# Gated cross-attention with a low-rank weight: W laid out transposed, its low-rank part added by VectorE in SBUF

**Profile.** How to read it: one execution, slowest core, us unless ns; L and a number is a source line. 1 busy time by engine, 2 the same in 40 slices (tenths; PEclk the granted TensorE clock), 3 DMA queues, 4 the chain that set the end, 5 groups by cost and what they waited for, 6 DMA issues and landing times.

```text
span 301.1 us, 6508 instructions
## 1 busy us (share of the span) xinstructions
PE 294.9 (98%) x2072; PEld 282.1 (94%) x2072; DVE 230.4 (77%) x799; ACT 182.8 (61%) x538; POOL 223.9 (74%) x274
## 2 busy tenths in 40 slices
PE   7999999999999999999999999999999999999994
PEld 4899999999999999999999999999999999999994
DVE  3787778885887778788497787778777887788785
ACT  2775666563775666566465666567666755675652
POOL 4477877785687877777578877787788778877864
PEclk9999999999999999999999999999999999999999
DMA  7863765452785494465266578544445555444113
GB/s 202 336 196 138 244 211 210 144 189 90 257 273 208 155 262 172 168 210 211 86 184 200 210 244 295 199 147 157 168 177 211 210 208 183 149 163 165 47 70 139
DMA packets 16895, 56.39 MB, mean 187 GB/s; under 512 B 2135, under 2 KB 2407, under 8 KB 16862
## 3 DMA queue, kind: packets, MB, share of 16 engines
q1 hardware_dynamic: 16425, 55.19, 53.1%
q10 hardware_dynamic: 436, 0.80, 0.8%
HBM read 35.84 MB, written 16.78 MB: 175 GB/s over the span
## 4 chain that ended last, share of the span: by engine, by line
PE 95%; DMA 2%; DVE 1%; ACT 0%; ACTq 0%; POOLq 0%; issue 0%; DVEq 0%; POOL 0%
PE y_ps L633 68%; PE a_ps L692 10%; PE y_ps L701 10%; PE y_ps L672 2%; PE c_ps L623 2%; DMA low_out_sb<-in_low_out 2%; PE a_ps L640 1%; PE y_ps L644 1%; PE c_ps L633 1%; PE y_ps L779 0%; PE y_ps L783 0%; PE y_ps L775 0%; PE c_ps L614 0%; ACT squares L522 0%; DVE x L878 0%; DVE up_st L996 0%
## 5 line engine op out<-in xcount | busy, mean ns | idle before, releaser
L633 PE MATMUL y_ps<-wc,xT 128*128 128x256 f32 x1512 | 223.3, 301 | 0.0
L633 PEld LDWEIGHTS y_ps<-wc,xT 128*128 128x128 f32 x1512 | 209.4, 189 | 1.9
L406 POOL TENSOR_TENSOR x_bias<-x,bias_g 128x512 f32<-128x512 f32 x63 | 81.4, 1292 | 56.2 <-DVE x L878 56.2
L392 POOL TENSOR_TENSOR xT<-xt_raw,xT 128x512 fp32r<-128x512 f32 x64 | 83.0, 1298 | 0.1
L508 ACT ACTIVATE expd<-y_ps,neg_max,rs 128x77 f32<-128x77 f32 x63 | 26.2, 416 | 79.0 <-DVE neg_max L861 79.0
L419 POOL TENSOR_TENSOR rs<-stat_eps,half_neg 128x2 f32<-128x2 f32 (+1 forms) x66 | 45.6, 690 | 5.2
L922 DVE SCALAR_TENSOR_TENSOR o_sb<-y_ps,rs,x_bias 128x512 f32<-128x512 f32 x63 | 46.8, 743 | 0.2
L522 ACT ACTIVATE squares<-x,x_nmean 128x512 f32<-128x512 f32 x63 | 44.7, 710 | 1.9 <-DVE x_nmean L886 1.9
L701 PEld LDWEIGHTS y_ps<-stacks,pT 110*128 110x128 f32 x254 | 39.3, 190 | 5.5
L850 DVE BATCH_NORM_STATS2 bn<-x_sb 128x6 f32<-128x512 f32 x64 | 43.8, 684 | 0.0
L878 DVE SCALAR_TENSOR_TENSOR x<-a_ps,x_sb 128x512 f32<-128x512 f32 x63 | 42.6, 677 | 0.5 <-PE a_ps L692 0.4
(11 more groups left out here) (102 smaller groups left out, 193.2 us busy)
## 6 DMA issues: line engine op xcount, KB each, us to landing
x_sb<-in_x SPq DMA_DIRECT2D x32, 512.0 KB, 4.4
xt_raw<-in_xt SPq DMA_DIRECT2D x31, 512.0 KB, 5.3
out<-o_sb SPq DMA_DIRECT2D x31, 512.0 KB, 3.0
stacks<-v_hi SPq DMA_DIRECT2D x2, 308.0 KB
w_all<-in_w SPq DMA_DIRECT2D x2, 256.0 KB, 6.5
stacks<-v_hi SPq DMA_DIRECT2D x2, 252.0 KB
stacks<-v_lo SPq DMA_DIRECT2D x2, 252.0 KB
stacks<-v_hi SPq DMA_DIRECT2D x2, 192.0 KB
```

The costliest lines, as they stand in the source:

```text
L392: pool.tensor_tensor(xT[:, k % TRING, 1, :, :], xt_raw[:, k % XRING // UNIT, k % UNIT, :, :], xT[:, k % TRING, 0, :, :].bitcast(F32), ALU. ...
L406: pool.tensor_tensor(x1_bias[:, q, :], x1[:, j, :], bias_g[:, :], ALU.add).then_inc(x1b_ready, 1)
L633: mm = pe.matmul(y_half(k, h)[:, 0:n], xT[:, k % TRING, part, c, :], wc[:, c, w, h * H:h * H + n], start=(c == 0 and part == 0 and w == 0) ...
```

**Timings so far.**

| what | value |
|---|---|
| time, median of 3 runs | 303.2 us (303.02 to 303.3) |
| profiled execution, its own time | 302.94 us |
| span of its trace | 301.1 us |
| TensorE (PE) busy | 294.9 us, 98% |
| VectorE (DVE) busy | 230.4 us, 77% |
| GpSimd (POOL) busy | 223.9 us, 74% |
| ScalarE (ACT) busy | 182.8 us, 61% |
| chain that ended last | PE 95%, DMA 2%, DVE 1% |
| granted TensorE clock, 0 to 60 us | 1.00 |
| low_out, from issue to its first reader | 5.2 us |
| low_in_sb's first reader | starts at 5.09 us |

**Reference program.**

```python
def xattn(h, ctx):                       # h: layernorm(x)
    probs = softmax(einsum('bsd,bvd->bsv', h, ctx))
    return einsum('bsv,bvd->bsd', probs, ctx)

def ffn(h, W, b, lora_down, lora_up, down_aux, up_aux):
    lilora = up_aux @ (lora_up @ (lora_down @ down_aux))    # ranks: 50, 4, 100
    return einsum('bsi,oi->bso', h, W) + b + einsum('bsi,oi->bso', h, lilora)

x = x + tanh(g_xattn) * xattn(layernorm(x), ctx)
x = x + tanh(g_ffn) * ffn(layernorm(x), W, b, ...)
```

**Change tried.** W comes from HBM transposed, so that a block of 128 of its input rows lies ready in `w_all`, and no transposes are made. The up factor takes the gate when ScalarE and VectorE split it, so the low-rank product comes out gated in its four banks. VectorE forms gate x W + product for each block, in place in `w_all`; ScalarE copies that to the high part, and the low part is the difference of the two in SBUF, by VectorE for blocks 0, 1 and 3 and by GpSimd for block 2. The low part of the context's columns goes from VectorE to GpSimd, and the first scores take their products in another order (low parts of `wc` last). `low_in` is padded from 100 to 112 rows and `low_out` from 50 to 64 rows of HBM, and the first context load takes 80 rows for 77. The first tile of transposed x is issued third in SyncE's queue, ahead of block 2 of W, and block 3 of W takes its place in ScalarE's queue.

```diff
@@ -40,6 +40,7 @@
     TAIL = 48
     PACK = (VP, V + TAIL, 2 * V - TAIL)
     BY = 16
+    V_UP = -(-V // BY) * BY
     assert TB == 2 * HB and VP + R <= 96 and D == 512 and B == 4 and TAIL % BY == 0 and V <= PACK[2] <= PACK[1] <= P
 
     x_units = x.rearrange("b (u p n) d -> (b u) p n d", p=P, n=UNIT)
@@ -98,7 +99,6 @@
         squares = sb("squares", [P, 2, D])
         x_sb = sb("x_sb", [P, XRING, D])
         xt_raw = sb("xt_raw", [P, XRING // UNIT, UNIT, KC, P])
-        w_part = w_all[:, 2:2 + KC * D].rearrange("p (c o i) -> p c o i", c=KC, o=KC)
 
         y_ps = ps("y_ps", [P, YRING, 2, D])
         a_ps = ps("a_ps", [P, D])
@@ -149,6 +149,10 @@
         def up_bank():
 
             return y_ps[0:LR, 0, 0, :]
+
+        def w_block(c):
+
+            return w_all[:, 2 + c * D:2 + (c + 1) * D]
 
         def w_bank(c):
 
@@ -161,9 +165,11 @@
         zeroed, ident_ok, tg_ok, biasg_ok = (sem(n) for n in ("zeroed", "ident_ok", "tg_ok", "biasg_ok"))
         low_mm, dn_hi_ok, dn_ok, up_hi_ok, up_ok = (
             sem(n) for n in ("low_mm", "dn_hi_ok", "dn_ok", "up_hi_ok", "up_ok"))
-        w_tr, w_hi_ok, w_lo_ok = (sem(n) for n in ("w_tr", "w_hi_ok", "w_lo_ok"))
+        low_rank_mm, w_sum_ok, w_hi_ok, w_lo_ok, third_lo_ok = (
+            sem(n) for n in ("low_rank_mm", "w_sum_ok", "w_hi_ok", "w_lo_ok", "third_lo_ok"))
         ld_first_xt, row0_ok, row_gate, row_gate_ok = (sem(n) for n in ("ld_first_xt", "row0_ok", "row_gate", "row_gate_ok"))
         c_own, c_centred, c_tr, ct_hi_ok, ct_lo_ok = (sem(n) for n in ("c_own", "c_centred", "c_tr", "ct_hi_ok", "ct_lo_ok"))
+        c_cols_lo = sem("c_cols_lo")
         c_cols, cw_mm, v_hi_ok, v_lo_ok = (sem(n) for n in ("c_cols", "cw_mm", "v_hi_ok", "v_lo_ok"))
         stacked = [sem(f"stacked{i}") for i in range(2)]
         ld_xt = [sem(f"ld_xt{i}") for i in range(XRING // UNIT)]
@@ -196,7 +202,7 @@
 
         def columns_done(n):
 
-            return 2 * n + 2 + (2 if n >= 2 else 0)
+            return 2 * n + 1 + (2 if n >= 2 else 0)
 
         def real(t):
 
@@ -322,8 +328,8 @@
 
             sp.dma_start(low_in_sb[:, :], low_in).then_inc(ld_in, 16)
             load_w(sp, 0)
+            sp.dma_start(xt_raw[:, 0, 0, :, :].rearrange("p c r -> p (c r)"), xt_in[0, :, 0:D]).then_inc(ld_first_xt, 16)
             load_w(sp, 2)
-            load_w(sp, 3)
             load_x(0, 0)
             load_x0t(1, ld_xt[0])
             load_xt(1, 1)
@@ -407,6 +413,10 @@
                 if not real(t):
                     if real(t + 2):
                         x_lo(t + 2, k + 2)
+                    if t == -2:
+                        pool.wait_ge(w_hi_ok, 3)
+                        pool.tensor_tensor(wc[:, 2, 1, 0:D], w_block(2), wc[:, 2, 0, 0:D].bitcast(F32), ALU.subtract)\
+                            .then_inc(third_lo_ok, 1)
                 q, a, b = (k + 2) % 4, 0 if real(t + 2) else 1, 2 if real(t - 1) else 1
                 if t == T - 2:
                     pool.wait_ge(third_var, 1)
@@ -433,6 +443,8 @@
 
             xt_landed(pool, 0, 0)
             pool.tensor_copy(xT[:, 0, 0, :, :], xt_raw[:, 0, 0, :, :]).then_inc(x0_hi, 1)
+            pool.wait_ge(ct_lo_ok, 1)
+            pool.tensor_copy(wc[:, :, 1, D:D + V], ct_part(0, 1)[:, :, 1:VP].bitcast(F32)).then_inc(c_cols_lo, 1)
             for k in (-2, -1):
                 step(k, k)
             pool.wait_ge(ld_b, 16)
@@ -442,10 +454,10 @@
 
         @block.scalar
         def _(act):
-            act.dma_start(c_rows[1:VP, :], ctx_in[0]).then_inc(ld_ctx, 16)
+            act.dma_start(c_rows[1:1 + V_UP, :], ctx_in.rearrange("b v d -> (b v) d")[0:V_UP, :]).then_inc(ld_ctx, 16)
             act.dma_start(low_out_sb[:, :], low_out).then_inc(ld_out, 16)
             load_w(act, 1)
-            act.dma_start(xt_raw[:, 0, 0, :, :].rearrange("p c r -> p (c r)"), xt_in[0, :, 0:D]).then_inc(ld_first_xt, 16)
+            load_w(act, 3)
 
             def ctx_rows_hi(n):
 
@@ -573,19 +585,19 @@
 
             act.wait_ge(low_mm, 1)
             act.activation(dn_st[:, :], a_ps[0:LR, :], ACT.Copy).then_inc(dn_hi_ok, 1)
-            act.wait_ge(low_mm, 2)
-            act.activation(up_st[:, :], up_bank(), ACT.Copy).then_inc(up_hi_ok, 1)
-            prep(0, TURN)
-            act.wait_ge(ct_hi_ok, 1)
-            act.activation(wc[:, :, 0, D:D + V], ct_part(0, 0)[:, :, 1:VP].bitcast(F32), ACT.Copy).then_inc(c_cols, 1)
             act.wait_ge(ld_w[0], 16)
             act.activation(tg[:, :], w_all[:, 0:2], ACT.Tanh).then_inc(tg_ok, 1)
             act.wait_ge(tg_ok, 1)
             act.activation(tg_row[:, :], tg[:, 0:1], ACT.Copy).then_inc(row_gate, 1)
+            act.wait_ge(low_mm, 2)
+            act.activation(up_st[:, :], up_bank(), ACT.Copy, scale=tg[0:LR, 1:2]).then_inc(up_hi_ok, 1)
+            prep(0, TURN)
+            act.wait_ge(ct_hi_ok, 1)
+            act.activation(wc[:, :, 0, D:D + V], ct_part(0, 0)[:, :, 1:VP].bitcast(F32), ACT.Copy).then_inc(c_cols, 1)
 
             for c in range(KC):
-                act.wait_ge(w_tr, c + 1)
-                act.activation(wc[:, c, 0, 0:D], w_bank(c), ACT.Copy, scale=tg[:, 1:2]).then_inc(w_hi_ok, 1)
+                act.wait_ge(w_sum_ok, c + 1)
+                act.activation(wc[:, c, 0, 0:D], w_block(c), ACT.Copy).then_inc(w_hi_ok, 1)
             ctx_rows_hi(0)
             x_hi(1, 1)
             all_tiles(step, prep, T - 2)
@@ -642,24 +654,28 @@
 
             def score_part(c, part, w):
                 return pe.matmul(y_half(0, 1)[:, 0:H + VP], xT[:, 0, part, c, :], wc[:, c, w, H:H + H + VP],
-                                 start=(c == 0 and part == 0 and w == 0), stop=(c == KC - 1 and part == 1), skip_group_check=True)
+                                 start=(c == 0 and part == 0 and w == 0), stop=(c == KC - 1 and w == 1), skip_group_check=True)
 
             def first_scores():
 
                 pe.wait_ge(x0_hi, 1)
-                pe.wait_ge(c_cols, 2)
-                pe.wait_ge(ct_lo_ok, 1)
+                pe.wait_ge(c_cols, 1)
                 for c in range(KC):
                     pe.wait_ge(w_hi_ok, c + 1)
                     score_part(c, 0, 0)
                     cw_part(c, 0, 0)
+                    pe.wait_ge(ct_lo_ok, 1)
                     cw_part(c, 1, 0)
-                for c in range(KC):
-                    pe.wait_ge(w_lo_ok, c + 1)
-                    score_part(c, 0, 1)
                 pe.wait_ge(xl_ready, 1)
                 for c in range(KC):
-                    mm = score_part(c, 1, 0)
+                    score_part(c, 1, 0)
+                pe.wait_ge(c_cols_lo, 1)
+                for c in range(KC):
+                    if c == 2:
+                        pe.wait_ge(third_lo_ok, 1)
+                    else:
+                        pe.wait_ge(w_lo_ok, min(c, 2) + 1)
+                    mm = score_part(c, 0, 1)
                 mm.then_inc(s_ready, 1)
                 for c in range(KC):
                     mm = cw_part(c, 0, 1)
@@ -769,30 +785,17 @@
                 x_product(b, b, 0, range(0, KC))
                 p_half(b, b, 0).then_inc(y_ready, 1)
 
-            def w_transposes(c):
-                pe.wait_ge(ld_w[c], 16)
-                for o in range(KC):
-                    pe.matmul(w_bank(c)[:, o * P:(o + 1) * P], w_part[:, c, o, :], ident[:, :],
-                              is_transpose=True, start=(o == 0), stop=False, skip_group_check=True)
-
             def low_rank(c):
-                pe.matmul(w_bank(c), dn_st[:, c * P:(c + 1) * P], up_st[:, :], start=False, stop=True,
-                          skip_group_check=True).then_inc(w_tr, 1)
+                pe.matmul(w_bank(c), dn_st[:, c * P:(c + 1) * P], up_st[:, :], start=True, stop=True).then_inc(low_rank_mm, 1)
 
             pe.wait_ge(ld_out, 16)
             pe.matmul(up_bank(), low_out_sb[:, 0:LR], low_out_sb[:, LR:LR + D], start=True, stop=True)\
                 .then_inc(low_mm, 1)
             prep(0, TURN)
-            w_transposes(0)
-            w_transposes(2)
             pe.wait_ge(dn_ok, 1)
             pe.wait_ge(up_ok, 1)
-            low_rank(0)
-            w_transposes(1)
-            low_rank(1)
-            low_rank(2)
-            w_transposes(3)
-            low_rank(3)
+            for c in range(KC):
+                low_rank(c)
             all_tiles(step, prep, T - 3)
             last_three()
 
@@ -993,21 +996,21 @@
             dve.tensor_tensor(dn_st[2 * LQ:LR, :], a_ps[2 * LQ:LR, :], dn_st[2 * LQ:LR, :].bitcast(F32), ALU.subtract)\
                 .then_inc(dn_ok, 1)
             dve.wait_ge(up_hi_ok, 1)
-            dve.tensor_tensor(up_st[LQ:2 * LQ, :], up_bank()[LQ:2 * LQ, :], up_st[LQ:2 * LQ, :].bitcast(F32),
-                              ALU.subtract).then_inc(up_ok, 1)
+            dve.scalar_tensor_tensor(out=up_st[LQ:2 * LQ, :], in0=up_bank()[LQ:2 * LQ, :], scalar=tg[LQ:2 * LQ, 1:2],
```

(30 more changed lines are left out.)

**Predicted.** The prediction took the kernel as bound by TensorE from the start of the first scores. It summed 0.8 us late scores + 0.3 wait - 0.7 earlier landing = +0.4 us, and predicted 303.5 us, range 302.5 to 304.5.

**Effect.** New time over old: 1.0106, so slower.

The changed kernel takes 306.61 us (305.88 to 306.88, six runs) against 303.25 us: ratio 1.0106, 95% interval 1.0095 to 1.0117. It is slower by about 3.4 us, outside the forecast range. The profiled execution took 306.86 us with a span of 305.1 us.

The account below looks back on a forecast made before the run.

Parts of the forecast that it names:

- Whatever delays the end of the first scores reaches the end of the kernel whole: From the first scores on, TensorE's chain is unbroken, so a shift of their end (15.96 us) passes one for one.
- Nothing is won or lost by removing the transposes: Ahead of the first scores: the 16 transposes removed from PE lie beside ScalarE's work, not on the chain.
- A falling clock: TensorE's clock falling in the gaps left by the transposes would cost some us more, at a chance of 5%.
- a sum ahead of each costs about 0.7 us: A VectorE sum of about 0.69 us a block ahead of every ScalarE high part; they start 0.7 us later.
- VectorE becomes the limit behind the sums: VectorE's sums, statistics and low parts run to 15.5 us; PE's last score ends at about 16.7, 0.8 us late.
- the 0.3: Estimated wait of 0.3 us behind the first scores, as VectorE reaches the first softmax and the stack's low rows later.
- The four sums: VectorE's four sums were forecast to run from 9.7 to 12.5 us, ahead of the statistics and three low parts.
- The padded factors land earlier: At the start, the padded factors should land earlier; 0.7 us was taken as given back.
- The bound: At most 0.9 us of an earlier landing counts, since matmuls hold PE to about 4.9 us.
- a credit of 0.7 us: The 0.7 us subtracted in the forecast sum for the padded factors landing earlier.

**Why the prediction was wrong.**

The main cause: with the transposes gone and the weight prepared on VectorE, TensorE was idle for 1.9 of the 5 us between 7 and 12 us (0.2 before), so its granted clock fell to 0.50 for 7 us, and at the same time VectorE's way to the first softmax became longer. These two limits lie side by side, and each hides the other. Five matmuls whose result nothing reads, put into TensorE's gaps, kept the clock at 1.00 and brought 306.61 to 305.74 us; leaving out VectorE's three low parts of the weight brought 306.48 us; both together 304.25 us, against 303.3 of the kernel before. In one of the eight executions with both, the mean clock was as low as in the changed kernel (0.987), and it took 306.96 us. The last 1 us was read from the trace and not taken away by a run: there the first score starts 1.05 us late.

- **Whatever delays the end of the first scores reaches the end of the kernel whole.** Right: the first scores end 3.54 us later (19.50 for 15.96), and the median is 3.36 us longer.
- **Nothing is won or lost by removing the transposes, since they lay beside ScalarE's work and not on the chain.** Here the prediction failed, twice. TensorE's busy time from 7 to 10 us fell from 2.80 to 1.57 us without them, and the clock fell after that. A falling clock was named, at 5%. It happened in all six executions, by their mean granted clock (0.987 to 0.991, against 0.997 to 1.000 before). The first scores' four blocks then cost about 1.13 us each for 0.61. What it costs depends on the other limit: 0.9 us with VectorE's chain in place, 2.2 us (306.48 to 304.25) with that chain shortened. And eight of the sixteen were on the chain of the kernel before, for 0.88 us (start us, us, what; L775 are transposes, L779 the low-rank products, L644 the first score):

```profile
9.19 0.47 PE y_ps L779
9.66 0.44 PE y_ps L775 x4
10.10 0.47 PE y_ps L779 x2
10.56 0.44 PE y_ps L775 x4
11.00 0.23 PE y_ps L779
11.23 0.15 PE y_ps L644
```

- **ScalarE's high parts release the first scores, and a sum ahead of each costs about 0.7 us.** The size of the sum was about right, the path was not. The high parts started 1.49 us behind the finished up factor, for 0.65 before, so 0.84 us were added. But the first score came 2.27 us behind the up factor, for 2.02 before, only 0.25 us more, because in the kernel before it had waited in TensorE's queue behind the lines above: its high part was ready by 10.42 us, when VectorE began the low part from it, and it started at 11.07.
- **VectorE becomes the limit behind the sums: the first scores end 0.8 us late, and 0.3 us of wait follow.** The mechanism was right; the 0.3 was the term too small. With the clock held at 1.00, TensorE started the first tile's product with the context 2.5 us late (22.41 for 19.92). Of that 0.46 us stood ahead of the product of `low_out` (7.08 for 6.62), about 1.0 us in the rest of the way to the end of the first scores (17.38 for 15.96), and 1.07 us behind it, where TensorE waited for the first softmax and for VectorE (0.27 and 0.48 us of idle time). That last part is what was not priced: `v_lo`, the low rows of the context, stood behind a subtraction of GpSimd for about 1 us (1.77 for 0.74 us), and letting VectorE go first took 305.74 to 304.69 us. The four sums themselves were sized well: 2.72 us together, for 2.8 taken.
- **The padded factors land earlier and give 0.7 us back, of at most 0.9.** Wrong in sign. `low_out` landed at 7.35 us in the changed kernel for 6.58; in six profiled executions with the new loads it landed at 6.8 to 7.5 us, in three with the old ones at 6.4 to 6.9. With the new loads alone the kernel before took 303.51 us (ratio 1.0008, 0.9998 to 1.0017): no gain, and at most a small loss. Padding, 80 context rows and the new order of x and W were changed together in these runs, so which of them moves the landing stays open. The bound was too high as well: ahead of the product of `low_out` TensorE ran the one of `low_in`, for 1.07 us from 5.09 us, after matmuls that ended at 4.99. So by the rows of the kernel before an earlier landing had about 0.56 us to give (6.62 less 4.99 and 1.07); this is an estimate.

The forecast sum of +0.4 us thus lost a credit of 0.7 us that never came, and missed two costs, the clock (0.9 to 2.2 us) and the wait behind GpSimd (about 1 us). That these are not additive is why no single repair brings the time back.

**What to carry to other kernels.**

Work on TensorE that seems to cost nothing can be what keeps its clock up: before taking it away ahead of a TensorE-bound stretch, look at what else the engine does there, and price the stretch at the lower clock as a likely case rather than a remote one. Read the path from the chain itself: an instruction can wait in its own engine's queue behind work that looks as if it lay beside the chain. A VectorE instruction with two inputs in SBUF can take more than twice its time when a chain that became longer brings it in just behind a GpSimd instruction (1.77 for 0.74 us here), so the order of the two engines belongs in the sum. Where one repair gives little, repair two at once in one run before giving a cause up: limits that lie side by side show only together.

**What was not expected of the hardware.**

The profile shows a granted clock of 1.00 from the start, but the first matmuls are long. The two matmuls of `low_in` (512 columns) took 592 to 647 ns each before and 1061 ns each in the changed kernel, at the same time of about 5 us and under the same clock of 1.00 in the windows. The view of `low_in_sb`, before and after:

```profile
L605 PE MATMUL a_ps<-low_in_sb x2: 592/620/647, 5.1 to 5.6; 100*68 100x512 f32 x2
```

```profile
L617 PE MATMUL a_ps<-low_in_sb x2: 1061/1061/1061, 5.2 to 6.0; 112*68 112x512 f32 x2
```

It isn't the padding: in the run that let VectorE go ahead of GpSimd, the same 112 rows took 590 and 614 ns. I read it as the lower clock at the start, lasting until 5 to 7 us by the execution, which the clock's records do not show; that is inferred from durations alone. In the run with the five more matmuls, where it lasted to 7 us, TensorE and not the landing of `low_out` released the next product (7.08 us).
